# The last tile's share of the router logits from its transposed rows and centred router weights

## What was changed

The logits' part of the last tile is written as `rstd * (x2 @ centred Wr)`: TensorE transposes the raw `x2` of the last tile, ScalarE copies it to SBUF, TensorE multiplies it by the router weights less their column means (prepared near tile 24), VectorE multiplies the 128x8 result by the inverse deviations, and a product with `avg` adds it to the logits. The column product is left with tiles 28 to 30. Block 30's sums are added between the last block's first two turns, the last tile's two halves are added by one reduction, its eps is added on VectorE, tiles 28 and 29 are transposed inside the last aggregate, and there are 2 + 1 `keep_busy` products ahead of the logits in place of 10. The first expert's `W1` high part is copied in two halves, each with its own signal.

```diff
-    FILL, WARM = 10, 21
+    W1_HI, W1_LO = (1, 2, 4, 4), (3, 5)
+    WARM = 21
...
+            act.wait_ge(x2_turned_done, 1)
+            act.activation(x2_turned[:, :], p_x2_turned, ACT.Copy).then_inc(x2_turned_kept, 1)
             act.wait_ge(exp_asked, 1)
...
-            for i in range(T):
+            for i in range(LAST):
                 inverse_deviation(i)
                 if i + 12 < T:
                     load(i + 12)
+            pool.wait_ge(var_last_done, 1)
+            pool.tensor_tensor(rstd2[:, LAST:T], var_last[:, :], neg_half[:, 0:1], ALU.pow).then_inc(rstd2_done, 1)
...
+                if i == 24:
+                    dve.wait_ge(wr_means_done, 1)
+                    dve.tensor_tensor(route[:, WR_CENTRED, :], route[:, WR_MEAN, :], p_wr_mean, ALU.subtract)\
+                       .then_inc(wr_centred, 1)
...
             turn_last(0)
+            add_high(T - 2)
+            add_low(T - 2)
             turn_last(1)
-            finish(T - 2)
+            stats2(T - 2)
+            normalise(T - 3)
             turn_last(2)
-            normalise(T - 3)
             aggregate_stats(T - 2)
             turn_last(3)
...
-            finish(LAST)
+            normalise(T - 2)
+            dve.wait_ge(agg_done, T)
+            dve.reciprocal(rdeg[:, LAST % 2:LAST % 2 + 1], p_agg[LAST % 4][:, 2 * D:DW]).then_inc(rdeg_done, 1)
+            dve.reduce_sum(agg_last[:, :], p_agg[LAST % 4][:, 0:2 * D].rearrange("p (k d) -> p d k", k=2), AX.X)\
+               .then_inc(hi_added, 1)
...
+            dve.scalar_tensor_tensor(x_res[:, LAST, :], agg_last[:, :], rdeg[:, LAST % 2:LAST % 2 + 1], x_res[:, LAST, :],
+                                     ALU.mult, ALU.add).then_inc(x2_done, 1)
+            stats2(LAST)
             aggregate_stats(LAST)
-            normalise(T - 2)
             dve.wait_ge(stats2_done, T)
-            dve.tensor_scalar(x_last[:, :], x_res[:, LAST, :], mv2[:, LAST, 0:1], None, ALU.subtract)\
-               .then_inc(last_less_mean, 1)
+            dve.tensor_scalar(var_last[:, :], mv2[:, LAST, 1:2], EPS, None, ALU.add).then_inc(var_last_done, 1)
             dve.wait_ge(chain, links[0])
             dve.wait_ge(col_summed, 1)
             dve.scalar_tensor_tensor(row(WR_SUMS), row(WR_MEAN), p_col, row(WR_REST), ALU.mult, ALU.add).then_inc(wr_scaled, 1)
+
+            dve.wait_ge(share_done, 1)
+            dve.wait_ge(rstd2_done, T)
+            dve.tensor_scalar(row(LAST_SHARE), p_share, rstd2[:, LAST:T], None, ALU.mult).then_inc(share_scaled, 1)
             normalise(LAST)
...
+                if k == 0:
+                    dve.tensor_copy(w1_hi[:, 0:P], w1_all[:, bass.ds(chosen[k] * F, P)]).then_inc(w1_ready, 1)
+                    dve.tensor_copy(w1_hi[:, P:F], w1_all[:, bass.ds(chosen[k] * F + P, F - P)]).then_inc(w1_ready, 1)
...
+                    if i == LAST and t == T // 2:
+                        turn_xn(T - 4)
+                    if i == LAST and t == 3 * T // 4:
+                        turn_xn(T - 3)
...
-                pe.wait_ge(last_less_mean, 1)
-                pe.wait_ge(rstd2_done, T)
-                pe.matmul(p_col, x_last[:, :], rstd2[:, LAST:T], start=False, stop=True).then_inc(col_summed, 1)
...
+                if i == 21:
+                    pe.wait_ge(wr_means_asked, 1)
+                    pe.matmul(p_wr_mean, avg[:, :], route[:, WR_MEAN, :], start=True, stop=True).then_inc(wr_means_done, 1)
...
-            turn_xn(T - 4)
-            turn_xn(T - 3)
+            turn_xn(T - 2)
             pe.matmul(p_logit, avg[:, :], br_all[:, :], start=True, stop=False)
-            keep_busy(FILL)
-            turn_xn(T - 2)
-            sum_up_last()
+            sum_up_three()
+            pe.wait_ge(x2_done, T)
+            pe.transpose(p_x2_turned, x_res[:, LAST, :], ident[:, :]).then_inc(x2_turned_done, 1)
+            keep_busy(2)
+            pe.wait_ge(wr_centred, 1)
+            pe.wait_ge(x2_turned_kept, 1)
+            pe.matmul(p_share, x2_turned[:, :], route[:, WR_CENTRED, :], start=True, stop=True).then_inc(share_done, 1)
             pe.wait_ge(wr_scaled, 1)
-            pe.matmul(p_logit, avg[:, :], route[:, WR_SUMS, :], start=False, stop=True).then_inc(logits_done, 1)
+            pe.matmul(p_logit, avg[:, :], route[:, WR_SUMS, :], start=False, stop=False)
+            keep_busy(1)
+            pe.wait_ge(share_scaled, 1)
+            pe.matmul(p_logit, avg[:, :], route[:, LAST_SHARE, :], start=False, stop=True).then_inc(logits_done, 1)
             turn_xn(LAST)
```

More of the change, by code:

```diff
@@ L77, in gnn_moe_kernel @@
         e_const = sb("e_const", [P, TOPK])
-        x_last = sb("x_last", [P, D])
+        x2_turned = sb("x2_turned", [P, P])
+        agg_last = sb("agg_last", [P, D])
+        var_last = sb("var_last", [P, 1])
         col_sum = sb("col_sum", [P, NF])
@@ L91, in gnn_moe_kernel @@
         (NEG_MAX_1, EXP_1, SUM_1, INV_SUM_1, WR_MEAN, CAPPED, TOP, NEG_MAX_2, EXP_2, SUM_2, INV_SUM_2, BELOW_TOP, EXP_3,
-         SUM_3, INV_SUM_3, TOP_WEIGHTS, REST_SUM, WR_SUMS, WR_REST, UNREAD) = range(20)
-        route = sb("route", [P, 20, E])
+         SUM_3, INV_SUM_3, TOP_WEIGHTS, REST_SUM, WR_SUMS, WR_REST, WR_CENTRED, LAST_SHARE, UNREAD) = range(22)
+        route = sb("route", [P, 22, E])
         top_idx = sb("top_idx", [P, 8], U32)
@@ L124, in gnn_moe_kernel @@
         p_col, p_logit, p_b1 = bank[7][:, 0:1], bank[6][:, 0:E], bank[7][:, P:P + E * NC]
+        p_wr_mean, p_x2_turned, p_share = bank[7][:, 2 * P:2 * P + E], bank[1][:, 0:P], bank[2][:, 0:E]
         p_y = [[bank[4 + 2 * s + h][:, 0:2 * P] for h in range(2)] for s in range(2)]
@@ L189, in gnn_moe_kernel @@
         sel_done = sem("sel_done")
-        last_less_mean = sem("last_less_mean")
+        wr_means_asked = sem("wr_means_asked")
+        wr_means_done = sem("wr_means_done")
+        wr_centred = sem("wr_centred")
+        var_last_done = sem("var_last_done")
+        x2_turned_done = sem("x2_turned_done")
+        x2_turned_kept = sem("x2_turned_kept")
+        share_done = sem("share_done")
+        share_scaled = sem("share_scaled")
         weigh = sem("weigh")
@@ L566, in _ @@
                     dve.wait_ge(weights_in, 16 * 4)
-                    dve.tensor_scalar(route[:, WR_MEAN, :], wr[:, :], float(P) / N, None, ALU.mult).then_inc(chain, 1)
-            links = [4]
+                    dve.tensor_scalar(route[:, WR_MEAN, :], wr[:, :], float(P) / N, None, ALU.mult).then_inc(wr_means_asked, 1)
+                if i == 24:
+                    dve.wait_ge(wr_means_done, 1)
+                    dve.tensor_tensor(route[:, WR_CENTRED, :], route[:, WR_MEAN, :], p_wr_mean, ALU.subtract)\
+                       .then_inc(wr_centred, 1)
+            links = [3]
             def link(ins):
@@ L594, in _ @@
             turn_last(0)
+            add_high(T - 2)
+            add_low(T - 2)
             turn_last(1)
-            finish(T - 2)
+            stats2(T - 2)
+            normalise(T - 3)
             turn_last(2)
-            normalise(T - 3)
             aggregate_stats(T - 2)
             turn_last(3)
-            dve.wait_ge(chain, 4)
             dve.wait_ge(xnt_copied, NF - 1)
@@ L605, in _ @@
             links[0] += 1
-            finish(LAST)
+            normalise(T - 2)
[3 more added lines that the diff above has]
+               .then_inc(hi_added, 1)
+            dve.wait_ge(bias_added, NF)
+            dve.wait_ge(rdeg_done, T)
+            dve.wait_ge(hi_added, T)
+            dve.scalar_tensor_tensor(x_res[:, LAST, :], agg_last[:, :], rdeg[:, LAST % 2:LAST % 2 + 1], x_res[:, LAST, :],
+                                     ALU.mult, ALU.add).then_inc(x2_done, 1)
+            stats2(LAST)
             aggregate_stats(LAST)
-            normalise(T - 2)
             dve.wait_ge(stats2_done, T)
-            dve.tensor_scalar(x_last[:, :], x_res[:, LAST, :], mv2[:, LAST, 0:1], None, ALU.subtract)\
-               .then_inc(last_less_mean, 1)
+            dve.tensor_scalar(var_last[:, :], mv2[:, LAST, 1:2], EPS, None, ALU.add).then_inc(var_last_done, 1)
             dve.wait_ge(chain, links[0])
@@ L636, in _ @@
                 chosen.append(dve.value_load(top_idx[0:1, k:k + 1], min_val=0, max_val=E - 1))
-                dve.tensor_copy(w1_hi[:, k * F:k * F + F], w1_all[:, bass.ds(chosen[k] * F, F)]).then_inc(w1_ready, 1)
-                dve.wait_ge(w1_ready, 2 * k + 1)
+                if k == 0:
+                    dve.tensor_copy(w1_hi[:, 0:P], w1_all[:, bass.ds(chosen[k] * F, P)]).then_inc(w1_ready, 1)
+                    dve.tensor_copy(w1_hi[:, P:F], w1_all[:, bass.ds(chosen[k] * F + P, F - P)]).then_inc(w1_ready, 1)
+                else:
+                    dve.tensor_copy(w1_hi[:, k * F:k * F + F], w1_all[:, bass.ds(chosen[k] * F, F)]).then_inc(w1_ready, 1)
+                dve.wait_ge(w1_ready, W1_HI[k * NC + NC - 1])
                 dve.tensor_tensor(w1_lo[:, k * F:k * F + F], w1_all[:, bass.ds(chosen[k] * F, F)],
@@ L746, in _ @@
```

(27 more changed lines are left out.)

## What the kernel has to compute

```python
# x: [4096, 128] f32, adj: [4096, 4096] int32 of 0 and 1
h = layernorm(x)
x2 = x + concat([adj @ h / rowsum(adj), h], 1) @ gnn_weight + gnn_bias
xn = layernorm(x2)                                   # eps 1e-5, no gamma or beta
logits = mean(xn, rows) @ Wr + br                    # one row of 8 experts
r = softmax(logits); r = softmax(r * min(1, capacity / load(r)))
top_w, top_i = top_k(r, 2); top_w = softmax(top_w)   # the same two experts for all rows
y = sum_k top_w[k] * (gelu(xn @ W1[top_i[k]] + b1) @ W2[top_i[k]] + b2)
out = x2 + layernorm(y + xn) * gamma + beta
```

## The kernel as it stood

| | |
|---|---|
| median of 3 runs | 243.1 us (242.09 to 243.14) |
| the profiled execution, its own time | 244.33 us |
| span of its trace | 242.5 us |
| mean granted TensorE clock | 0.984 |
| TensorE busy | 203.0 us (84%) |
| VectorE busy | 165.6 us (68%) |
| GpSimd busy | 163.3 us (67%) |
| ScalarE busy | 45.5 us (19%) |
| chain that ended last | DMA 36%, TensorE 34%, VectorE 18%, GpSimd 7% |

### Profiler output for the unedited kernel

The page is one execution under the profiler, slowest core; times in us unless marked ns, Lnnn a source line. Parts: engine busy times, 40 slices in busy tenths (PEclk is TensorE's granted clock), DMA queues, the critical chain, the costliest instruction groups (busy, mean ns, idle before and its releaser), DMA issues.

```text
span 242.5 us, 4599 instructions
## 1 busy us (share of the span) xinstructions
PE 203.0 (84%) x1564; PEld 174.8 (72%) x1564; DVE 165.6 (68%) x632; ACT 45.5 (19%) x100; POOL 163.3 (67%) x303
## 2 busy tenths in 40 slices
PE   1278874999999999999768787698689999999970
PEld 0256753888888888888656666586577999999960
DVE  0399999258868768665456555597457488888892
ACT  2025662000010010100100100100117444444330
POOL 7889999999997787845999321122113876666661
PEclk9999999999999999999999999999988999999996
DMA  7999999999999999999999999999692001111112
GB/s 163 249 112 106 106 104 108 105 105 107 105 107 104 107 104 106 106 106 106 104 105 107 105 104 107 102 101 99 68 328 93 3 27 44 43 43 46 43 50 59
DMA packets 28935, 24.23 MB, mean 100 GB/s; under 512 B 5088, under 2 KB 27760, under 8 KB 28912
## 3 DMA queue, kind: packets, MB, share of 16 engines
q0 software_dynamic: 21312, 16.79, 75.8%
q1 hardware_dynamic: 7008, 5.98, 8.6%
q10 hardware_dynamic: 592, 1.18, 1.8%
HBM read 72.17 MB, written 2.10 MB: 306 GB/s over the span
## 4 chain that ended last, share of the span: by engine, by line
DMA 36%; PE 34%; DVE 18%; POOL 7%; issue 3%; ACTq 0%; DVEq 0%; POOLq 0%
DMA adj_home<-in_adj_dram 32%; PE bank L754 13%; PE bank L840 10%; POOL adj_home L330 5%; DMA x_res<-in_x_dram 4%; DVE y_parts L501 4%; DVE turned_home L480 3%; DVE x_res L503 3%; PE bank L810 3%; PE bank L811 3%; PE bank L813 2%; DVE bn L445 2%; PE bank L775 2%; POOL rstd L385 1%; DVE adj_home L682 1%
## 5 line engine op out<-in xcount | busy, mean ns | idle before, releaser
L754 PE MATMUL bank<-y_parts,turned_home 128*128 128x257 f16 x1024 | 119.5, 274 | 16.7 <-DVE turned_home L480 13.3
L754 PEld LDWEIGHTS bank<-y_parts,turned_home 128*128 128x128 fp8e4 x1024 | 99.3, 98 | 34.0 <-issue 13.1
L480 DVE STREAM_TRANSPOSE turned_home<-adj_home 128x256 uint32<-128x256 uint32 x128 | 49.2, 424 | 26.7 <-DMA adj_home<-in_adj_dram 26.5
L334 POOL DMA_DIRECT2D adj_home<-in_adj_dram x116 | 64.0, 559 | 1.0 <-POOLq L875 0.9
L383 POOL TENSOR_TENSOR var<-mv,eps_const 128x1 f32<-128x1 f32 x32 | 6.2, 193 | 46.1 <-DVE mv L531 46.0
L840 PEld LDWEIGHTS bank<-adj_home,turned_home 128*128 128x128 f32 x256 | 30.4, 192 | 0.9
L840 PE MATMUL bank<-adj_home,turned_home 128*128 128x128 f32 x256 | 30.7, 275 | 0.0
L272 ACT ACTIVATE xn_hi<-bank 128x512 fp32r<-128x512 f32 x7 | 4.2, 597 | 126.8 <-PE bank L763 126.8
L300 ACT ACTIVATE turned_home<-bank,b_sel 128x512 f32<-128x512 f32 x28 | 18.6, 688 | 21.3 <-PE bank L813 19.7
L735 PE MATMUL bank<-wg,xs 128*128 128x256 f32 x64 | 17.9, 429 | 4.7 <-DVE x_res L503 3.2
L385 POOL TENSOR_TENSOR rstd<-var,neg_half 128x1 f32<-128x1 f32 x32 | 17.8, 556 | 2.5
(11 more groups left out here) (109 smaller groups left out, 245.0 us busy)
## 6 DMA issues: line engine op xcount, KB each, us to landing
adj_home<-in_adj_dram POOLq DMA_DIRECT2D x116, 128.0 KB, 25.1
out_dram<-adj_home SPq DMA_DIRECT2D x32, 64.0 KB
x_res<-in_x_dram SPq DMA_DIRECT2D x4, 256.0 KB, 6.3
x_res<-in_x_dram ACTq DMA_DIRECT2D x4, 256.0 KB, 9.6
adj_home<-in_adj_dram POOLq DMA_DIRECT2D x16, 64.0 KB, 42.4
adj_home<-in_L_ffn_W_dram SPq DMA_DIRECT2D x1, 1024.0 KB, 5.8
adj_home<-in_adj_dram POOLq DMA_DIRECT2D x16, 32.0 KB, 40.5
adj_home<-in_L_ffn_b_dram SPq DMA_DIRECT2D x1, 512.0 KB, 9.2
```

Source lines behind the costliest of these rows:

```text
L334: pool.dma_start(adj_8[s][L * q:L * q + L, :, :], adj_v[i // E8, i % E8, q]).then_inc(adj_in[s], 16)
L480: dve.transpose(adj_t[i % TURNS][:, c // P:(c + QP) // P, :, :].rearrange("p w r e -> p w (r e)").bitcast(U32) .rearrange("p w (m c) -> p ...
L754: mm = pe.matmul(p_agg[i % 4], adj_t[i % TURNS][:, t // E4, :, t % E4], y_parts[:, t, :], start=(t == 0), stop=(t == T - 1))
```

## Timing with the edit

Run time went down by 0.53%.

The changed kernel takes 241.66 us (median of 22 runs, 240.91 to 243.41) against 243.14 us (22 runs, 241.88 to 245.4): a ratio of 0.9947, 95% interval 0.9929 to 0.9965, which is 1.29 us (243.14 x 0.0053), between 0.85 and 1.73 us. The two medians by themselves lie a little further apart, 1.48 us (a ratio of 0.9939); gains are told by the ratio on record. The forecast was 241.7 us.

A forecast was written before the change was run, and what follows sets the result against it. TensorE runs nearly gapless from the first hidden product, so the serial stretch before its start counts. Terms of 0.8, 0.2 and 0.5 us give logits 1.5 us earlier, some lost in hand-offs: 241.7 us, range 240.3 to 243.2.

The forecast's parts named there:

- the new order of the last block's turns: Before the last aggregate: block 30's additions move into VectorE's 2.27 us wait ahead of the second last-block turn; 0.8 us.
- the half clock behind the logits: Fillers ahead of the first hidden product, at granted clock 0.57: if that stays, they shift with the logits, gain passes whole.
- up to another microsecond: Fillers behind the logits: if the clock stays high there, up to this much more comes back.
- the 0.5 us of the forecast: Between power and logits: the ready share is multiplied by the power's result at once, leaving out the column product; 0.5 us.
- The single reduction and eps on VectorE: Last tile's statistics: one sum in place of two dependent additions, and eps on VectorE; perhaps 0.2 us.
- The rival of the forecast: Ahead of the logits: fewer fillers, earlier half clock lasting into router and first hidden products; 243.6 us, no own chance given.

## Review

### Why the prediction was right

**The time held, the sum did not, and that they agree to 0.04 us is luck.** 241.7 us was forecast and 241.66 us measured, but two terms were wrong in opposite directions: the new order of the last block's turns was taken for 0.8 us and gave about a quarter of a microsecond, not clear of zero, and the half clock behind the logits was taken to stay as it was, while the runs below speak for its being met less often after the change, which makes up for the turns. (The forecast named up to another microsecond if the clock stayed high, but left it out of its sum.)

**The main cause of the gain is the last tile's share, computed apart from the column sums.** With the column product put back alone, and everything else of the change kept, the kernel took 243.02 us, a ratio to the kernel before of 1.0000 [0.9975, 1.0026], where the full change stands at 0.9947. It works in two ways. The path from the last landing of adjacency bytes (the moment at which SyncE issues the next load) to the maximum of the logits is 4.77 us with the share and 5.28 us with the column product: 0.51 us, since VectorE only multiplies a ready 128x8 share when the power on GpSimd (the inverse deviation) ends, and the column product and the wait behind it fall away. That is the 0.5 us of the forecast. And TensorE, which with the column product stands idle for 1.27 us waiting for the inverse deviation, has work in that time: a transpose, a share product and a router product more than with the column product (both kernels have the same three unread products). In the trace of the changed kernel the 21 unread products behind the logits then ran at full clock.

**The clock is the other part of the gain.** By the medians it is the larger one, but not clear of the noise. The 21 `keep_busy` products behind the logits, whose results nobody reads, took 2.50 us at full clock (2.4 GHz) and 4.02 to 4.13 us where the clock fell to half (1.2 GHz) as they began. They stand ahead of the hidden products on the same engine, and the first weights are there about 2.7 us after the maximum of the logits; so at half clock the hidden products start 3.8 to 3.9 us after it in place of 2.7, and from the maximum to the end it is 62.7 to 62.8 us in place of 61.5 to 61.7. That the work of TensorE ahead of the logits has a part in it was tested by putting nine more unread products into the 1.27 us wait: the path to the logits stayed at 5.28 us, in the trace the granted clock stayed at 1.00, and the kernel went from 243.02 to 242.20 us (ratios 1.0000 [0.9975, 1.0026] and 0.9959 [0.9933, 0.9986]; all 12 executions lie between 241.60 and 242.66 us, and eight of the 12 with three products above that). The full change, whose path is 0.51 us shorter still, stands at 0.9947, only 0.0012 or 0.3 us lower, which these intervals do not tell from zero. So nine products that nobody reads gave most of what the share gives, and how the 1.29 us divide between path and clock is not shown by the times. Busy time of the 4 us ahead of the maximum of the logits and of the 2 us behind it (PE, PEld, DVE, ACT, POOL, then granted clock, DMA share and GB/s), with the column product and 3 unread products:

```profile
173.97:177.97 4.00, 2.33 (x20) 1.97 (x19) 2.15 (x9) 0.00 (x0) 0.55 (x1) 0.98 0.95 300
177.97:179.97 2.00, 2.00 (x10) 1.41 (x11) 0.92 (x7) 0.89 (x5) 0.00 (x0) 0.50 1.06 292
```

with the column product and 12 unread products:

```profile
174.94:178.94 4.00, 3.34 (x30) 2.85 (x28) 2.16 (x10) 0.00 (x0) 0.55 (x1) 1.00 0.99 323
178.94:180.94 2.00, 2.00 (x19) 1.77 (x18) 0.91 (x7) 0.90 (x5) 0.00 (x0) 1.00 1.06 291
```

and in the changed kernel:

```profile
173.50:177.50 4.00, 3.40 (x29) 2.77 (x27) 2.35 (x10) 0.28 (x1) 0.55 (x1) 1.00 0.83 259
177.50:179.50 2.00, 2.00 (x20) 1.77 (x19) 0.91 (x7) 0.90 (x5) 0.00 (x0) 1.00 1.07 318
```

TensorE was busy for 2.33 us ahead of the maximum where the clock then fell to 0.50, and for 3.34 and 3.40 us in the two where it stayed at 1.00. But equal busy times have both outcomes. The kernel before with ten unread products, profiled once as it was and once with the new order of turns, has

```profile
175.75:179.75 4.00, 3.19 (x28) 2.71 (x27) 2.28 (x9) 0.00 (x0) 0.76 (x2) 1.00 1.06 342
179.75:181.75 2.00, 2.00 (x13) 1.50 (x12) 0.91 (x7) 0.90 (x5) 0.00 (x0) 0.65 1.08 298
...
174.44:178.44 4.00, 3.18 (x28) 2.71 (x27) 2.28 (x9) 0.00 (x0) 0.77 (x2) 1.00 1.00 305
178.44:180.44 2.00, 2.00 (x19) 1.77 (x18) 0.91 (x7) 0.90 (x5) 0.00 (x0) 1.00 1.06 291
```

and the changed kernel with 13 products behind the logits was busy for 3.39 us ahead of them and then fell to 0.64. In all three of the nine traces in which the second quarter of the last block came late (the kernel before, the changed kernel with the column product and three unread products, and the changed kernel with 13 products) the clock fell; in the other six it fell in two, both variants of the kernel before (three products ahead of the logits, and 13 behind them). So a late quarter, which leaves TensorE idle for 0.80 to 1.02 us ahead of its products, may have a part in the fall, and no run separates it from the rest. The times show that nine more products save about 1 us; that they do it by making the fall rarer is argued from one trace of each kernel.

The Trainium skill, page "TensorE: Matmul & The Clock Gate", Part 1, says of the gate that "activity releases the throttle"; the times with 3 and 12 products agree (243.02 and 242.20 us). It also says there that the same kernel meets the gate differently from run to run. No kernel was traced twice here, but near relatives agree with it: of three kernels with the old router path and ten products ahead of the logits, two show the clock fall (0.65 and 0.58 in the 2 us behind the maximum) and the third does not (1.00).

**The step that failed was the term for the turns, 0.8 us in the sum: it was read off a wait that most executions do not have.** The forecast read a wait of 2.27 us for the second quarter of the last block, saw block 30's sums standing behind it, and counted 0.8 us for moving them into it. Where the quarter does come late the mechanism holds, but a wait of that length is not there in most executions. In the one profiled, the second turn began 2.71 us after the first and the last reciprocal came 2.46 us after the last landing. In three other executions with the old order the second turn began 1.40 to 1.42 us after the first, in the one with three unread products only some 0.3 us after block 30's aggregate was done (170.48 against 170.16), which is less than one of its two additions of 0.35 us; and the last reciprocal came 1.62 us after the last landing, exactly as with the new order. With the new order a late second quarter costs nothing: in two of its five executions it came 2.49 and 2.50 us after the first turn, and the reciprocal 1.63 and 1.64 us after the last landing. Late in three executions of nine, times 0.84 us, is an estimate of 0.3 us on the average, and the times say about the same: with the new order alone the kernel took 242.99 us (ratio 0.9989 [0.9966, 1.0013], 0.27 us), with the old order in the changed kernel 242.18 us (0.9957 against 0.9947, 0.24 us), neither clear of zero. By these rows the 1.62 us are hardly to be shortened by an order of VectorE's work, since the last quarter still has to be turned (0.45 us) and multiplied (1.07 us) behind its landing.

**The small terms.** The single reduction and eps on VectorE were put at 0.2 us and measured 0.14 us (2.48 to 2.34 us from the reciprocal to the end of the power): 0.11 us of it eps (0.89 to 0.78 us from the start of the last statistics to the start of the power), 0.03 us the reduction. The first half of `W1` saves 0.07 us: from the copy to the hidden product it is 0.37 us against 0.44 us where the whole is copied and the clock is high. Unforecast, and small.

**The rival of the forecast, that fewer unread products ahead of the logits bring the half clock earlier, cost the gain and give 243.6 us, did not come about.** With 3 in place of 10 in the kernel before, it took 243.25 us (ratio 1.0006 [0.9975, 1.0038]). The changed kernel has three as well, but with the transpose and the share product between and behind them. The concern was of the right kind: with three and the column product the kernel took 243.02 us and the gain was gone, and with twelve it took 242.20 us.

**What stays open** is how often the clock falls before and after the change. By the traces it fell in four of five kernels with the column product and no more than ten unread products, and in one of four with the wait filled, each profiled once. An estimate from those counts and the 1.15 us between the two groups (62.75 less 61.6): (0.8 - 0.25) x 1.15 = 0.6 us, which with 0.71 us of path (0.50, 0.14 and 0.07) is 1.3 us, and with the turns' quarter 1.6 us; the measured 1.29 us, with its interval from 0.85 to 1.73, does not choose between them. Nine executions do not settle such shares, and one run speaks for a smaller part: with 13 in place of 21 products behind the logits the kernel before should have gained about half a microsecond wherever the clock was low, and it took 243.26 us (ratio 1.0013 [0.9982, 1.0045]). Open is also why the changed kernel with the column product, which keeps the 0.14 us of the small terms and the new order of turns (0.27 us), shows none of it; these 0.4 us lie inside its interval, 0.6 us either way.

### What to carry to other kernels

One trace gives the length of an instruction well (the last reciprocal took 0.17 us and the last power 0.55 us in all nine), but the arrival of a transfer only once: before counting on a wait for data, look for it in another execution. On a serial stretch ahead of a TensorE stage it is worth writing a late term as TensorE work that runs beside the statistics, since that shortens the path and fills the engine's wait at once. If products that only keep the engine busy are used at all, such a wait was the place for them here: nine there moved the ratio from 1.0000 to 0.9959, while eight fewer directly ahead of the real work brought nothing that can be told from zero. That test is cheap and belongs ahead of a rewrite, since it shows how much of the gain the clock alone gives.

### What the hardware showed that was not expected

- One reduction of 2 x 128 values from PSUM took 0.41 us, longer than either of the two additions of 0.35 us that it takes part in replacing. From the start of the reciprocal to the end of `x2` it is 0.98 us with it and 1.01 us without.
- Fewer unread products at half clock do not give back their length: with 13 of them the first hidden product began 1.1 us earlier after the logits than with 21, but ran for 0.77 us in place of 0.47, and 0.55 us was left at the end (62.2 us from the maximum against 62.75 us).
- The second quarter of the last block came at different times in different executions, in kernels with the same transfers in the same order: with the old order of turns it was turned 1.40 to 1.42 us after the first in three, and 2.71 us in one; with the new order, which has two additions ahead of it, 2.04 to 2.05 us in three and, after a wait for its bytes, 2.49 and 2.50 us in two.
